# Remainders of expert weights and even tokens moved from GpSimd to VectorE, more zero products ahead of the transposes, another order of units

## The edit

VectorE makes the remainders of the expert weights (`ew0` to `ew3`) and of the even tokens (`ev1`), which GpSimd made. `warm` has six products instead of four; the list of TensorE has eight `fi26` instead of seven, and `wc` and three `fi26` stand ahead of `t0`. The other units keep what they do and stand in another order.

```diff
 ORDER = {
     "PE":
-        "warm fi26 bb t0 wc fi26 fi26 fi26 w0 fi26 fi26 fi26 t1 y0 t2 t3 w1 w2 w3 y1 y3 z1 z0 z3 y2 a0 a3 a1 z2 X30 X10 "
-        "a2 X00 X20 X40 X50 Et0 X41 H41 Ex0 X51 H51 Ew00 El0 Ew01 X60 Eo0 X61 Eb00 Et1 Eb01 H61 Eb02 Ex1 X62 El1 H62 Eq00 "
...
+        "warm fi26 fi26 wc fi26 t0 fi26 fi26 fi26 fi26 bb fi26 t1 w0 t2 w1 t3 y0 w2 y1 w3 z0 z1 y3 a0 z3 a1 a3 y2 X30 z2 "
+        "X10 a2 X00 X20 X40 X50 Et0 X41 H41 X51 Ex0 H51 El0 Ew00 Ew01 X60 Eo0 X61 Et1 Eb00 Eb01 H61 Eb02 Ex1 X62 El1 H62 "
...
     "ACT":
-        "loads table bb t0 wc t1 t2 t3 y1 y0 lw0 y3 ew0 y2 a0 ew1 a3 ew2 ew3 a1 G30 G10 T30 a2 G00 T10 T00 G20 T20 eb G40 "
-        "ev0 T40 G50 lw6 T50 G41 Ex0 lw3 T41 lw4 G51 T51 lw5 G60 Eo0 T60 Em00 G61 Ex1 T61 Em01 Em02 G62 Eo1 T62 Em03 G63 "
...
+        "loads table t0 wc bb t1 t2 y0 t3 y1 lw0 ew0 y3 ew1 a1 a3 a0 ew2 y2 G30 G10 a2 T30 G00 T10 T00 G20 T20 lw3 G40 "
+        "T40 ev0 G50 T50 G41 eb T41 Ex0 lw5 G51 lw4 T51 G60 T60 Eo0 Em00 Em01 G61 Ex1 lw6 T61 Em02 G62 Eo1 T62 Em03 Em10 "
+        "G63 T63 ew3 G64 Ex2 T64 Em11 G65 Em12 T65 G66 Em13 Eo2 T66 Em20 Em21 Em22 Ex3 Em23 Eo3 Em30 Em31 Em32 Em33",
     "DVE":
-        "ls0 w0 ls1 ls3 w1 w3 ls2 w2 z1 z0 z3 a0 eb0 lw0 a3 a1 z2 C30 eb1 a2 C10 eb2 C00 K10 eb3 K00 C20 eb4 K30 K20 C40 "
-        "Es0 K40 C50 b1 En0 K50 C41 lw3 K41 Ex0 L41 C51 Ep0 Eg0 K51 L51 Ec0 Er0 Eh0 lw4 C60 K60 Es1 L60 Em00 En1 C61 Ex1 "
...
+        "ls0 ls1 w0 ls3 w1 ls2 w3 eb0 z0 z1 ew0 z3 w2 lw0 eb1 a1 a3 eb2 a0 ew2 z2 C30 ew1 C10 a2 C00 K10 K30 K00 C20 K20 "
+        "eb3 lw3 C40 eb4 K40 Es0 C50 En0 K50 C41 ev1 K41 Ex0 b1 L41 C51 Ep0 Eg0 K51 L51 Ec0 Er0 Eh0 lw4 C60 lw5 K60 Es1 "
...
     "Pool":
-        "const lp0 lp1 lp3 gbias lp2 ew0 mask ew1 ew2 e20 e11 e13 e10 e12 ew3 p0 ev1 e30 e23 e21 e22 e31 p1 e4 p2 p3",
+        "const lp0 mask lp1 lp3 gbias lp2 e20 e11 e13 e10 e12 p0 e30 e23 e21 e22 e31 p1 e4 p2 p3",
 }
...
-        N_WARM = 4
+        N_WARM = 6
```

## What the kernel has to compute

```python
def gnn(x, adj, ...):                       # x: 32 x 256 x 128, adj: 256 x 256
    h = relu(adj @ (x @ Wg0 + bg0))
    h = relu(adj @ (h @ Wg1 + bg1))
    for p in 1..4:                          # one LSTM per window width p
        wins = h[:, :T//p*p].reshape(-1, p, 128)
        last = lstm_last(Wih[p-1], Whh[p-1], bih[p-1], bhh[p-1], wins)
        h[:, p-1::p] = last                 # last state goes to each window's last token
    return h

def ffn(x):                                 # 32 experts, hidden 32, the router's best one
    idx = argmax(x @ router_w.T + router_b)
    h = relu(x @ W1[idx] + b1[idx])
    return relu(h @ W2[idx] + b2[idx])

x = x + gnn(layernorm(x), adj, ...)
x = x + ffn(layernorm(x))
```

## Where the time went without the edit

| what | value |
|---|---|
| time, median of 3 | 94.0 us (93.97 to 94.03) |
| the profiled execution | 93.78 us, span of its slowest core 92.0 us |
| TensorE busy | 85.5 us, 93% of the span, 584 products |
| VectorE busy | 62.8 us, 68% |
| ScalarE busy | 51.2 us, 56% |
| GpSimd busy | 25.1 us, 27% |
| TensorE idle for h ahead of the pair streams | 1.4 us |
| expert remainders on GpSimd | 4 pieces, 1.27, 1.78, 1.30 and 1.27 us |
| remainder of the even tokens on GpSimd | 1.59 us |

### One profiled run, no edit

How to read it: one execution, slowest core, us unless ns; L and a number is a source line. 1 busy time by engine, 2 the same in 40 slices (tenths; PEclk the granted TensorE clock), 3 DMA queues, 4 the chain that set the end, 5 groups by cost and what they waited for, 6 DMA issues and landing times.

```text
span 92.0 us, 1758 instructions; the slowest of 8 cores (91.1 to 92.0 us)
## 1 busy us (share of the span) xinstructions
PE 85.5 (93%) x584; PEld 76.0 (83%) x584; DVE 62.8 (68%) x176; ACT 51.2 (56%) x121; POOL 25.1 (27%) x60
## 2 busy tenths in 40 slices
PE   4999999999939999969999999999999999999980
PEld 1378988899936888867999999999999999999970
DVE  0304364367584898996988999689869979582820
ACT  4140318399999998738277472927394824405600
POOL 6530805976049460930130004003000003000000
PEclk9999999999999999999999999999999999999999
DMA  1288999940000000000000000000010001001001
GB/s 39 75 256 175 241 278 338 344 182 7 0 0 7 0 0 0 4 0 0 7 0 0 0 0 0 7 0 0 0 57 4 0 7 57 0 0 64 0 0 57
DMA packets 2859, 5.07 MB, mean 55 GB/s; under 512 B 449, under 2 KB 1826, under 8 KB 2850
## 3 DMA queue, kind: packets, MB, share of 16 engines
q1 hardware_dynamic: 2848, 4.96, 17.7%
q10 hardware_dynamic: 2, 0.00, 0.0%
HBM read 4.43 MB, written 0.52 MB: 54 GB/s over the span
## 4 chain that ended last, share of the span: by engine, by line
PE 86%; DVE 5%; ACT 4%; issue 1%; POOL 1%; DVEq 0%; ACTq 0%; POOLq 0%
PE bank L538 12%; PE bank L539 11%; PE bank L540 11%; PE bank L556 8%; PE bank L634 7%; PE bank L765 4%; PE bank L551 3%; PE bank L688 3%; PE bank L693 3%; PE bank L689 3%; PE bank L681 3%; ACT gact L865 3%; PE bank L582 3%; PE bank L699 2%; PE bank L546 2%; PE bank L591 2%
## 5 line engine op out<-in xcount | busy, mean ns | idle before, releaser
L865 ACT ACTIVATE gact<-bank,gbias 128x256 f32<-128x256 f32 (+1 forms) x52 | 21.6, 490 | 10.0 <-PE bank L693 5.8
L891 ACT ACTIVATE hm_hi<-bank 128x512 fp32r<-128x512 f32 x16 | 9.3, 595 | 6.3 <-PE bank L540 4.7
L920 DVE SCALAR_TENSOR_TENSOR hm_lo<-bank,hm_hi 128x512 fp32r<-128x512 f32 x16 | 10.8, 682 | 2.4 <-ACT hm_hi L891 2.3
L538 PE MATMUL bank<-xn2T_hi,ew_hi 128*128 128x256 f32 x32 | 11.3, 354 | 0.0
L432 POOL TENSOR_TENSOR ve<-mv,eps 128x2 f32<-128x2 f32 x8 | 1.8, 228 | 31.0 <-DVE mv L929 31.0
L538 PE MATMUL bank<-hm_hi,ew_hi 128*128 128x256 f32 x32 | 9.5, 297 | 0.0
L539 PE MATMUL bank<-xn2T_hi,ew_lo 128*128 128x256 f32 x32 | 9.0, 281 | 0.0
L540 PE MATMUL bank<-xn2T_lo,ew_hi 128*128 128x256 f32 x32 | 9.0, 280 | 0.0
L539 PE MATMUL bank<-hm_hi,ew_lo 128*128 128x256 f32 x32 | 8.9, 279 | 0.0
L540 PE MATMUL bank<-hm_lo,ew_hi 128*128 128x256 f32 x32 | 8.9, 278 | 0.0
L634 PE MATMUL bank<-hp,lw_raw 128*128 128x256 f32 x28 | 6.9, 385 | 1.6 <-DVE hp L1023 1.4
(11 more groups left out here) (133 smaller groups left out, 237.8 us busy)
## 6 DMA issues: line engine op xcount, KB each, us to landing
lw_raw<-in_lstm_w SPq DMA_DIRECT2D x3, 512.0 KB, 10.5
ew_raw<-in_expert_w SPq DMA_DIRECT2D x1, 528.0 KB, 9.6
x_nat<-in_x_nat SPq DMA_DIRECT2D x4, 128.0 KB, 4.3
ew_raw<-in_expert_w SPq DMA_DIRECT2D x1, 512.0 KB, 7.4
xT<-in_xT SPq DMA_DIRECT2D x1, 512.0 KB, 11.0
out_x<-x_nat SPq DMA_DIRECT2D x4, 128.0 KB, 1.8
adj_raw<-in_adjT SPq DMA_DIRECT2D x1, 256.0 KB, 4.8
lw_raw<-in_lstm_w SPq DMA_DIRECT2D x1, 256.0 KB, 5.5
```

The lines of the kernel that those rows point to most:

```text
L538: nc.tensor.matmul(o, w_hi, r_hi, start=start, stop=False)
L865: nc.scalar.activation(gact[:, BUFFER[k], q, 0:N], gate_ps(k, i, q), ACT.Tanh if q == G_ else ACT.Sigmoid, bias=gbias[:, b:b + 1]).then_in ...
L891: nc.scalar.activation(hm_hi[i % NHM][:, :], mid_bank(k, j)[:, :], ACT.Relu).then_inc(hm_hi_ready, 1)
L920: return nc.vector.scalar_tensor_tensor(out=dst, in0=src, scalar=0.0, in1=hi.bitcast(F32), op0=ALU.max, op1=ALU.subtract)
```

## A guess before measuring

The prediction took TensorE to bound the kernel, busy for 93% of the span from the first LSTM gates on. It summed 94.0 - 1.6 (earlier first gates) + 0.3 (VectorE's added work) = 92.7 us, range 91.8 to 93.8.

## On the chip

Run time went down by 0.8%.

The changed kernel takes 93.27 us (median of 4, 93.16 to 93.35); the kernel before took 94.02 us beside it. The ratio is 0.992, with a 95% interval of 0.991 to 0.994. The profiled execution took 93.34 us, 93.78 before. Spans are 90.2 to 91.5 us over the cores, 91.1 to 92.0 before, and their means 90.9 and 91.7.

What follows compares the result with a forecast made beforehand.

Steps and rivals of the forecast that it cites:

- the added zero products: At TensorE's front: two more 512-column products cost 0.9 us and two more fills 0.2 to 0.4 us.
- The bias product breaks the dense stretch: TensorE's front, 3.62 to 5.82 us: one-row bias product and single transposes, slow and mostly waiting; dense work fills this hole.
- The clock was forecast to rise at 5.5 us instead of 9.8 us: TensorE's front: dense work from 1.31 to about 5.6 us gives 2.4 GHz from about 5.5 us instead of 9.8.
- The lead at the first gates: First LSTM gates on TensorE start 1.2 to 1.8 us earlier than the 19.9 us of before; 1.6 us was summed.
- a gain of 2.1 us: TensorE's front: what ran from 5.6 to 9.8 us at half rate takes about half, 2.1 us.
- The wait for h ahead of the pair stream: TensorE, behind the first gates: the 1.4 us wait hangs on gates and cells and moves along whole.
- VectorE's added work: VectorE takes five remainders of 0.68 us, 3.4 us, and gets back about 1.5 us; 0.3 us of the gain is given back.

## Looking back

### Why the prediction was right, and by how much it overshot

The main cause of the outcome is that TensorE's clock rises earlier. In the kernel before, it rose at 8.0 to 10.3 us, 9.4 us on the mean of the cores; in the changed kernel at 4.5 to 7.2 us, 5.9 us on the mean. What made the difference is the place of the one-row bias product. With it alone put back behind the warm products, the changed kernel took 94.98 us instead of 93.27 us, though the products were the same in number and kind. On six of its eight cores the clock rose at 8.8 to 10.9 us, as late as in the kernel before, and the added zero products came on top.

The pair stream below is the LSTM of window 2; its first product is the first to need an h. Stream 6 comes behind it.

- **The bias product breaks the dense stretch, and the change mends it.** This was the core of the forecast, and it held. The front of the change alone, on the kernel before, gave the whole gain: 93.27 us, ratio 0.994 (0.991 to 0.996). The Trainium skill, in "TensorE: Matmul & The Clock Gate", section "What's actually happening", puts it as "the default state is throttled, and activity releases the throttle". By that, filling the start with products pays, and the traces agree: products of 256 columns went from 0.213 us to 0.109 us behind the rise. The forecast called the bias product and the transposes mostly waiting. The profile shows no idle time of TensorE there, and the bias product took 1.15 us before the rise and 0.62 us behind it. The transposes were not moved by themselves.
- **The clock was forecast to rise at 5.5 us instead of 9.8 us.** The mean of the changed kernel fits, 5.9 us, but 9.8 us was read from one core, whose clock rose at 10.3 us. On the mean the rise moved by 3.5 us and not 4.3, and from the latest core to the latest (10.3, 7.2) by 3.1. What was missed is that the rise differs from core to core by 2.7 us in one execution of one program, and the time is that of the slowest core. The Trainium skill, same page and section, calls the window over which activity is watched "free-running" against the kernel's start. The traces agree: the cores, which run the same program, show different instants, 4.5 to 7.2 us.
- **The lead at the first gates was forecast at 1.2 to 1.8 us, and 1.6 us went into the sum.** This is the mis-sized term: the lead at the pair stream was 1.0 us on the mean and 0.8 us on the slowest cores. The forecast's own terms did not give it either: a gain of 2.1 us less 0.9 us and 0.2 to 0.4 us for the added zero products is 0.8 to 1.0 us. An estimate from the traces comes out near the measured lead: half of the 3.5 us is 1.75 us, and the added products (two of 512 columns, two of 256) take 0.65 us at the high level's 0.109 us for 256 columns, which leaves 1.1 us. The products of the first gates did start 1.65 us earlier on the mean (19.53, 17.88), but 0.44 us of it is one batch's second weight product, which now comes behind them. With the new front and the old order they started 0.99 us earlier, and so did the pair stream.
- **The wait for h ahead of the pair stream was to move along whole.** It grew from 1.43 to 1.58 us. It was 1.58 us with the remainders back on GpSimd as well, and 1.42 to 1.44 us with the new front and the old order, so the order brought it.
- **VectorE's added work was to give back 0.3 us.** The stretch from the pair stream to stream 6 grew by 0.25 us, and 0.22 us of it went away with the remainders back on GpSimd. The size was right, the pieces were not: the remainder of the even tokens took 1.06 us, not 0.68. With them back on GpSimd the kernel took 93.08 us, not told apart from 93.27 us. "GPSIMD Engine Reference" of the Trainium skill, section "Specifications", has GpSimd's interfaces to the on-chip memory (SBUF) shared with VectorE, with contention for VectorE's instructions with two inputs from there. The traces agree: the product of two tensors beside GpSimd took 1.10 us instead of 0.41.
- **The added zero products were counted as 1.1 to 1.3 us of cost.** Two of them could be tried alone: with four products of 512 columns at the start instead of six, the time was 93.26 us, so these two cost nothing that shows in it. In one execution of that kernel, a core waited 1.0 us for its first weight, and its clock rose only at about 14 us.

In sum, 93.27 us against 92.7 us: the direction and the mechanism held, the gain was 0.75 us and not 1.3. The miss is in the lead, 1.0 us or less against 1.6; the time behind it was forecast nearly right. Neither the moved remainders nor the new order behind the front brought a gain that shows. With the old front they made the kernel slower than before, 94.9 us, of which 0.3 us is a wait of TensorE that only this combination has.

### What to carry to other kernels

At the start of a kernel that TensorE bounds, look at what stands between the products of zeros, not only at whether TensorE is idle: here two narrow products of 1.15 us together, placed early, held the rise of the clock back by several microseconds on most cores, though the engine shows as busy. Try such work behind the rise. On several cores, judge by the slowest: ask on how many of them the clock rises late, and compare the cores of one execution before explaining a difference between kernels. And before element-wise work is moved from GpSimd to VectorE, count both durations: here VectorE took on 1.06 us to be rid of a stretch of 0.69 us, and the time stayed the same.

### What the runs showed of the hardware that was not expected

- The instant of the rise differs by 2.3 to 2.7 us between cores that run the same instructions at the same times (8.0 to 10.3 us before, 4.5 to 7.2 us after), and the pair stream follows with 0.9 and 1.3 us.
- With the bias product early, the cores fell into two groups, 4.3 and 5.0 us against 8.8 to 10.9 us, so 90.3 to 90.5 us against 92.2 to 93.1 us, in one execution.
- The granted clock column read 1.00 throughout, also from 1.31 to 4.05 us. There four products of 512 columns took 1.89 us and six took 2.74 us, so 0.43 us for each further one; at 2.4 GHz 512 columns are 0.21 us. The spacing of zero products was the only reading of the level here.
- The subtraction of 128x512 numbers took 0.68 us for a weight and 1.06 us for the even tokens on the same engine. The latter reads and writes with strides; whether that is the reason was not tried.
